# Four adjacency columns packed in one bf16 number ahead of the transposes of the first layer's attention

### What is the reference?

```python
def _L0_gnn_ref(x, adj, W, a_origin, a_dst):
    mx = jnp.einsum('nf,hfd->hnd', x, W)
    s_i = jnp.einsum('hnd,hd->hn', mx, a_origin)
    t_j = jnp.einsum('hnd,hd->hn', mx, a_dst)
    logits = s_i[:, :, None] + t_j[:, None, :]
    masked = jnp.where(adj[None] > 0, logits, neg_inf)
    attn = jax.nn.softmax(masked, axis=-1)
    out_h = jnp.einsum('hij,hjd->hid', attn, mx)
...
h = jnp.maximum(_layernorm(x, axis=-1), 0.0)
x = x + _L0_gnn_ref(h, adj, W, a_origin, a_dst)
h = jnp.maximum(_layernorm(x, axis=-1), 0.0)
x = x + _L1_gnn_ref(h, adj, Wks, Wqs, Wvs, Wo)   # masked by the same adj
```

### What was edited?

The columns are cut into four quarters of W = 1024. VectorE packs them: it starts from `(rows > 0) * 2` of the last quarter in bf16, adds `rows > 0` of the next quarter, doubles, and so on; with the second doubling 128 is added, so that the four bits come to stand at fixed places of the bf16 number's mantissa. TensorE transposes 8 blocks in place of 32, into a PSUM tile of two buffers. VectorE unpacks from PSUM, read as 16-bit integers: four shifts with a mask of bits, which leave 0x4000, the number 2.0 in bf16, or 0 in `colsT`. The sums are thus doubled above and below the division, and the bound in the final test is halved. ScalarE, which no longer copies, makes the mask from `colsT` with half the scale. VectorE's order within a tile is now unpack (next tile), pack (two tiles ahead), diagonal of the mask (this tile), finish (this tile).

```diff
+    BITS = 4
+    NG = NT // BITS
+    W = NG * P
+    FOLDS = 2 * BITS - 3
+    LEAD = 128.0
+    TWO = 0x4000
...
-        rows01 = s.sb("rows01", [P, 2, N], BF16)
+        packed = s.sb("packed", [P, 2, W], BF16)
...
-        psT = s.ps("psT", [P, 4, 1024], BF16)
+        psT = s.ps("psT", [P, 2, W], BF16)
...
                     if not last:
-                        sp.wait_ge(cast, t + 1)
+                        sp.wait_ge(packed_ready, t + 1)
...
             def turn(t, k):
-                pe.wait_ge(cast, t + 1)
-                for g in range(NG):
-                    pe.wait_ge(cols_ready, NG * t + g + 1)
-                    for j in range(TG):
-                        col = (g * TG + j) * P
-                        last = nc.tensor.transpose(psT[:, g, j * P:(j + 1) * P], rows01[:, k, col:col + P], c.ident_bf[:])
-                    last.then_inc(turned, 1)
+                pe.wait_ge(packed_ready, t + 1)
+                for j in range(NG):
+                    last = nc.tensor.transpose(psT[:, k, j * P:(j + 1) * P], packed[:, k, j * P:(j + 1) * P], c.ident_bf[:])
+                last.then_inc(turned, 1)
...
-                    act.wait_ge(summed, t + 1)
-                    act.wait_ge(masked, t + 1)
-                    for g in range(NG):
-                        act.wait_ge(turned, NG * t + 2 * NG + g + 1)
-                        nc.scalar.activation(colsT[:, k, g * TG * P:(g + 1) * TG * P], psT[:, g, 0:TG * P], ACT.Copy).then_inc(cols_ready, 1)
+                    act.wait_ge(cols_ready, BITS * t + BITS)
+                    act.wait_ge(mask_out[k], (t - k) * 8 + 16)
+                    nc.scalar.activation(mask[:, k, :], colsT[:, k, :], ACT.Copy, scale=-MASKED / 2.0, bias=MASKED).then_inc(raised, 1)
...
-            def cast_rows(t, k):
+            def pack_rows(t, k):
+
                 dve.wait_ge(rows_in[k], (t - k) * 8 + 16)
-                dve.wait_ge(turned, NG * t + NG)
-                nc.vector.tensor_scalar(rows01[:, k, :], rows[:, k, :], 0.0, None, ALU.is_gt).then_inc(cast, 1)
-
-            def make_mask(t, k):
-
-                dve.wait_ge(cols_ready, NG * t + 2 * NG)
-                dve.wait_ge(mask_out[k], (t - k) * 8 + 16)
-                nc.vector.tensor_scalar(mask[:, k, :], colsT[:, k, :], -MASKED, MASKED, ALU.mult, ALU.add).then_inc(raised, 1)
+                dve.wait_ge(turned, t + 1)
+                nc.vector.tensor_scalar(packed[:, k, :], rows[:, k, (BITS - 1) * W:], 0.0, 2.0, ALU.is_gt, ALU.mult).then_inc(folded, 1)
+                for n, b in enumerate(range(BITS - 2, -1, -1)):
+                    dve.wait_ge(folded, FOLDS * t + 2 * n + 1)
+                    add = nc.vector.scalar_tensor_tensor(packed[:, k, :], rows[:, k, b * W:(b + 1) * W], 0.0, packed[:, k, :], ALU.is_gt, ALU.add)
+                    if b == 0:
+                        add.then_inc(packed_ready, 1)
+                    else:
+                        add.then_inc(folded, 1)
+                        dve.wait_ge(folded, FOLDS * t + 2 * n + 2)
+                        nc.vector.tensor_scalar(packed[:, k, :], packed[:, k, :], 2.0, LEAD if b == 1 else 0.0, ALU.mult, ALU.add).then_inc(folded, 1)
+
+            def unpack(t, k):
+
+                dve.wait_ge(turned, t + 3)
+                dve.wait_ge(summed, t + 1)
                 dve.wait_ge(raised, t + 1)
+                bits = psT[:, k, :].bitcast(U16)
+                for b in range(BITS):
+                    nc.vector.tensor_scalar(colsT[:, k, b * W:(b + 1) * W].bitcast(U16), bits, 14 - b, TWO, ALU.logical_shift_left,
+                                            ALU.bitwise_and).then_inc(cols_ready, 1)
+
+            def raise_diagonal(t, k):
+                dve.wait_ge(raised, t + 3)
                 diag = mask[:, k, ds(t * P, P)]
                 nc.vector.tensor_tensor(diag, diag, c.diag_mask[:], ALU.max).then_inc(masked, 1)
...
+                    if not (last and k == 1):
+                        unpack(t + 1, 1 - k)
                     if not last:
-                        cast_rows(t + 2, k)
-                    if not (last and k == 1):
-                        make_mask(t + 1, 1 - k)
+                        pack_rows(t + 2, k)
+                    raise_diagonal(t, k)
                     finish(t, k)
 
-            cast_rows(0, 0)
-            cast_rows(1, 1)
-            make_mask(0, 0)
+            pack_rows(0, 0)
+            pack_rows(1, 1)
+            unpack(0, 0)
...
-            link(nc.vector.tensor_scalar(good[:, 0:NT * H], rsum[:].rearrange("p t g h -> p (t g h)"), 256.0 / E_MOST, None, ALU.is_le))
+            link(nc.vector.tensor_scalar(good[:, 0:NT * H], rsum[:].rearrange("p t g h -> p (t g h)"), 128.0 / E_MOST, None, ALU.is_le))
```

More of the change, by code:

```diff
@@ L32 @@
 BF16 = mybir.dt.bfloat16
+U16 = mybir.dt.uint16
 ALU = mybir.AluOpType
@@ L497, in gat_attention @@
     NT, H, dh, HG, N = sh.NT, sh.H, sh.dh, sh.HG, sh.N
-    TG = 8
-    NG = NT // TG if NT >= TG else 1
-    TG = NT // NG
+    BITS = 4
[4 more added lines that the diff above has]
+    TWO = 0x4000
+    assert NT % BITS == 0
     with ExitStack() as ctx:
@@ L518, in gat_attention @@
         x_in = [s.sem(f"x_in{k}") for k in range(2)]
-        cast = s.sem("cast")
+        folded = s.sem("folded")
+        packed_ready = s.sem("packed_ready")
         turned = s.sem("turned")
@@ L562, in _ @@
         def _(pe):
-            pe.sem_inc(turned, 2 * NG)
+            pe.sem_inc(turned, 2)
             pe.sem_inc(summed, 2)
             def turn(t, k):
-                pe.wait_ge(cast, t + 1)
-                for g in range(NG):
-                    pe.wait_ge(cols_ready, NG * t + g + 1)
-                    for j in range(TG):
-                        col = (g * TG + j) * P
-                        last = nc.tensor.transpose(psT[:, g, j * P:(j + 1) * P], rows01[:, k, col:col + P], c.ident_bf[:])
-                    last.then_inc(turned, 1)
+                pe.wait_ge(packed_ready, t + 1)
+                for j in range(NG):
+                    last = nc.tensor.transpose(psT[:, k, j * P:(j + 1) * P], packed[:, k, j * P:(j + 1) * P], c.ident_bf[:])
+                last.then_inc(turned, 1)
             def step(i, last):
@@ L579, in step @@
                         turn(t + 1, 1 - k)
-                    pe.wait_ge(cols_ready, NG * t + 2 * NG)
+                    pe.wait_ge(cols_ready, BITS * t + BITS)
                     pe.wait_ge(x1_ready, t + 1)
@@ L594, in _ @@
         def _(act):
-            act.sem_inc(cols_ready, NG)
             def step(i, last):
@@ L609, in _ @@
         def _(dve):
+            dve.sem_inc(raised, 2)
             dve.sem_inc(masked, 2)
```

### Where does the old version spend its time?

How to read it: one execution, slowest core, us unless ns; L and a number is a source line. 1 busy time by engine, 2 the same in 40 slices (tenths; PEclk the granted TensorE clock), 3 DMA queues, 4 the chain that set the end, 5 groups by cost and what they waited for, 6 DMA issues and landing times. The chain is left out here.

```text
span 3133.0 us, 86361 instructions
## 1 busy us (share of the span) xinstructions
PE 2892.8 (92%) x34480; PEld 1703.2 (54%) x34480; DVE 2027.4 (65%) x2874; ACT 2023.7 (65%) x2616; POOL 64.1 (2%) x105
## 2 busy tenths in 40 slices
PE   5979999987998699999899999899999989999989
PEld 2568888874443345555455555445545545555544
DVE  5543334433332588788687887777878868888854
ACT  3622222214332589898798898888988968889941
POOL 0000000001000000000000000100000000000000
PEclk9989999998999899999899999999999989999989
DMA  3056666646323723113711311722113441311245
GB/s 124 0 192 234 234 229 225 224 164 183 121 87 102 182 56 79 46 46 74 169 46 46 86 49 46 170 54 64 46 47 89 103 96 46 89 46 46 49 158 170
DMA packets 132103, 337.66 MB, mean 108 GB/s; under 512 B 44448, under 2 KB 69024, under 8 KB 113376
## 3 DMA queue, kind: packets, MB, share of 16 engines
q1 hardware_dynamic: 118784, 285.58, 30.5%
q0 software_dynamic: 13024, 47.45, 6.7%
HBM read 249.04 MB, written 83.95 MB: 106 GB/s over the span
## 5 line engine op out<-in xcount | busy, mean ns | idle before, releaser
L1737 DVE TENSOR_TENSOR at_plo<-at_e,at_phi 128x1024 f16<-128x1024 f32 x1024 | 1254.7, 1225 | 280.6 <-ACT at_phi L1703 277.3
L1701 ACT ACTIVATE at_e<-at_psS 128x1024 f32<-128x1024 f32 x1024 | 1049.7, 1025 | 308.9 <-PE at_psS L1654 308.9
L1668 PEld LDWEIGHTS at_psO<-at_v,at_phi 128*128 128x128 f16 x8192 | 722.1, 98 | 441.6 <-issue 404.8
L1668 PE MATMUL at_psO<-at_v,at_phi 128*128 128x129 f16 x8192 | 878.8, 224 | 7.2 <-ACT at_o L1719 5.5
L1669 PE MATMUL at_psO<-at_v,at_plo 128*128 128x65 f16 x8192 | 841.1, 195 | 0.0
L1669 PEld LDWEIGHTS at_psO<-at_v,at_plo 128*128 128x128 f16 x8192 | 736.6, 99 | 0.0
L1643 PE MATMUL at_psS<-at_qa,at_ks 128*128 128x512 f16 x2048 | 622.5, 386 | 114.8 <-issue 76.7
L1703 ACT ACTIVATE at_phi<-at_psS 128x640 f16<-128x640 f32 x1024 | 715.9, 699 | 0.0
L585 PE MATMUL ga_psO<-l_emx,ga_colsT 128*128 128x260 f16 x4096 | 459.1, 273 | 0.0
L1734 DVE CAST at_phi<-at_e 128x384 f16<-128x384 f32 x1024 | 363.2, 355 | 137.6 <-ACT at_e L1701 132.2
L585 PEld LDWEIGHTS ga_psO<-l_emx,ga_colsT 128*128 128x128 bf16 x4096 | 393.8, 96 | 58.0
(11 more groups left out here) (115 smaller groups left out, 1407.3 us busy)
## 6 DMA issues: line engine op xcount, KB each, us to landing
ga_rows<-in_adj SPq DMA_DIRECT2D x32, 2048.0 KB, 9.2
at_v<-v_parts SPq DMA_DIRECT2D x32, 1032.0 KB, 11.0
mask_tiles<-ga_mask SPq DMA_DIRECT2D x32, 1024.0 KB, 11.0
at_mask<-mask_tiles POOLq DMA_DIRECT2D x64, 512.0 KB, 12.4
at_ks<-k_high SPq DMA_DIRECT2D x32, 512.0 KB, 5.9
at_ks<-k_low SPq DMA_DIRECT2D x32, 512.0 KB, 7.3
at_kd<-k_high SPq DMA_DIRECT2D x32, 512.0 KB, 8.6
v_parts<-qkv_v SPq DMA_DIRECT2D x64, 129.0 KB, 2.1
```

The lines of the kernel that those rows point to most:

```text
L1668: nc.tensor.matmul(o_cols, phi[:, x, qc], v[:, k, kt * VC:(kt + 1) * VC], start=first and q % OB == 0, stop=False, skip_group_check=True)
L1701: nc.scalar.activation(e[:, x, :], psS[:, par, :], ACT.Exp, scale=scale / W_SCALE).then_inc(high_done, 1)
L1737: nc.vector.tensor_tensor(plo[:, x, :], e[:, x, :], phi[:, x, :], ALU.subtract).then_inc(lo_done, 1)
```

### What were the times without the change?

| | before |
|---|---|
| median of three runs | 3136.7 us (3128.11 to 3139.22) |
| the profiled execution | 3134.56 us, span 3133.0 us |
| TensorE busy | 2892.8 us (92%) |
| VectorE busy | 2027.4 us (65%) |
| ScalarE busy | 2023.7 us (65%) |
| sums of this stage, L585 | 459.1 us of TensorE, x4096, first at 185.4 us, last at 696.0 us |
| transposes of this stage, L572 | 64.1 us of TensorE, x1024 |
| TensorE busy, 350 to 450 us | 99.96 us, granted clock 1.00 |
| VectorE busy, 350 to 450 us | 37.69 us |
| ScalarE busy, 350 to 450 us | 22.63 us |

### Faster or slower?

Change in run time: +2.8%.

The changed kernel takes 3219.24 us (3217.91 to 3222.74, four runs) against 3133.39 us for the kernel before, measured beside it. The ratio is 1.0277, with a 95% interval of 1.0257 to 1.0297. That is slower by 86 us, inside the range of the prediction; the profiled executions have spans of 3217.6 and 3133.0 us.

The account below looks back on a forecast made before the run. The prediction took the serial loop through VectorE and the adjacency load, 17.6 us a tile, as the bound: 1.7 x 30 = 51 us plus some 9 us at the start, giving 3197 us, range 3162 to 3235 us.

Parts of the forecast that it names:

- a second loop through VectorE and the load: In the changed stage before the change: VectorE's cast recurs after 15.89 us, as long as TensorE's 15.98 us between neighbouring tiles' sums.
- the packing takes 5.5 us: On VectorE, per tile, in place of the 2.29 us cast: 5.5 us; cast, mask and diagonal together took 3.8 us.
- the unpacking takes 4.7 us and costs nothing: On VectorE: about 4.7 us of unpacking falls into the wait for the adjacency rows and costs nothing.
- the load gives back 0.5 us: At the adjacency load: very first rows took 7.8 us from issue to cast, so the load is let give back 0.5 us.
- TensorE waits: In the changed stage: the loop takes 17.6 us a tile, and TensorE, at about 14.9 us, waits.
- the loop gets 2.2 us longer: In VectorE's loop: packing with the diagonal takes 5.9 us where cast, mask and diagonal took 3.8, so 2.2 us more.
- 9 us at the start: Ahead of the first sum: the two packings and the unpacking add some 9 us.
- The terms as listed: VectorE's packing: cast of 1024 f32 elements 0.62 us, three mixed adds 1.2 each, two bf16 doublings 0.37 each, waits 0.4.
- the later stages are untouched: Behind the changed stage: the change leaves the later stages untouched; no added time is put there.
- The way to the other side: Mixed adds at 0.6 us, load in 8 us: TensorE's 14.9 us rules, 3105 us; faster by over 0.5% given 0.08.

### Why was the prediction right about the direction and the stage, and wrong about the rest of the kernel?

The measured time, 3219 us against 3133 us, has two causes of nearly equal size. About 48 us are from the changed stage: VectorE's packing lengthens a serial loop from 16.1 to 17.5 us a tile. About 36 us are from the second layer's attention, where TensorE's loop came to stand 202 instructions earlier in its program: 35 us more of waits at the loop's 14 returns. The forecast of 3197 us knew only the first.

1. Forecast: a second loop through VectorE and the load is as long as TensorE's work on a tile. Right, and it decided whether the stage got slower or faster. The loop runs from the rows' arrival through VectorE's work, the first steps of finish and the issue of the load, to the next arrival. With the load issued as soon as its buffer was packed, and all else of the change kept, the tile fell to 14.6 us and the kernel took 3135.0 us in place of 3219 us. With the packing made 1.46 us longer, the kernel took 3260.4 us.

2. Forecast: the packing takes 5.5 us. Right: it runs from 356.90 to 362.30 us, 5.4 us, with 1.23 us for each mixed add, which takes an f32 and a bf16 operand. The Trainium skill (VectorE: DVE Perf Modes, "The perf-mode tier table") has `tensor_tensor` at one element a cycle with f32 operands, and a plain `tensor_scalar` at up to four with bf16. The trace agrees, with 1.23 us for a mixed add of 1024 elements and 0.43 us for a doubling of as many, though the mixed add is a `scalar_tensor_tensor`.

3. Forecast: the unpacking takes 4.7 us and costs nothing. That it costs nothing was right: with the unpacking issued twice the kernel took 3221.2 us, 2 us more than without. The size was too high: four shifts took 2.48 us. The 4.7 us is four operations at about the 1.2 us of a mixed add. The same page ("Why PSUM operands drop a tier") gives two a cycle as the most for 16-bit data from PSUM, and the measured 0.62 us for 1024 elements agrees.

4. Forecast: the load gives back 0.5 us, and TensorE waits. Right: from issue to landing it is 8.6 us at the median, where it was 9.2, and TensorE waits some 3 us a tile. With the diagonal of the mask done ahead of the packing, so that the mask's store goes out behind the load again, the load took 9.1 us; the chain ahead of it was half a microsecond shorter, and the kernel's time did not change, 3219.2 us.

5. Forecast: the loop gets 2.2 us longer, and 0.5 go back, so 1.7 us over 30 tiles, 51 us, and 9 us at the start. Mis-sized. The terms as listed (0.62, three of 1.2, two of 0.37, 0.4 of waits) add up to 5.4 us, with the diagonal to 5.6 and not 5.9, so by them the loop gets 1.8 us longer and not 2.2. Measured, VectorE's part of the loop grew by 2.0 us a tile, from 6.75 to 8.76 us, and the load gave back 0.6 us: 1.4 us a tile. The stretch of sums grew by 44.1 us, and its start moved by 4.2 us (by 5.8 us with only dead matmuls added to the program). Of the difference from 9, the quicker unpacking gives 2.2 us by an estimate from its two sizes; the rest is not accounted for. The stage was put at 60 us and cost 48.

6. Forecast: the later stages are untouched. This step failed. Their instructions are the same, but the second layer's attention took 2008.4 us in place of 1971.9 us. With 101 matmuls that are never executed put into TensorE's program behind the changed stage, so that the loop of 3,422 instructions started again at instruction 6,321, it took 1973.3 us and the kernel 3178.5 us. With 27 such matmuls in the kernel before, it took 2007.7 us and that kernel 3169.9 us in place of 3132 us. TensorE's waits for "issue" (for nothing that the profile shows) at the scores were 17 with 77 us in the two kernels with the first place, and 28 with 109 and 112 us in the two with the second. In each of these waits a 16 KB packet of instructions is fetched.

7. The way to the other side: the mixed adds run at twice the rate and the load lands in 8 us, for 3105 us. It did not come: the adds took 1.23 us and the load 8.6 us. TensorE had the time that it needed, 14.9 us a tile (14.6 with the load issued early); only the loop stood before it.

The range held the time in part by luck: a stage put 12 us too high made up for a third of the 36 us left out, and the centre was still 22 us low.

### What carries over to other kernels?

Where an engine is busy all the time, look for a serial loop of the same length through another engine and a transfer before counting what the busy engine saves: here 1.4 us less on TensorE came to 1.4 us more a tile, until the load was issued earlier. And when a change adds or removes instructions on an engine, compare the later stages too, at the returns of loops with long bodies; matmuls in a branch that is never taken tell a loop's place in the program apart from everything else.

### What did the runs show of the hardware that was not expected?

- Instructions that are never executed change the time. 54 more of them on TensorE ahead of a loop of 3,422 made the kernel before 1.3% slower, and 202 more made the changed one 1.3% faster (3219.2 to 3178.5 us). At 11 of the 14 returns of the loop, ScalarE's wait for scores went from 2.6 to 3.7 us up to 5.5 to 6.4 us; where TensorE had one wait of 3.55 us in one place, it had two, of 2.74 and 2.42 us, in the other.
- The trace has the packets of a DMA queue for instructions, 16 KB each. In the kernels before and after and in the two with dead matmuls, every one of these waits (17, 28, 17 and 28) has such a packet in it, which lands 1.2 to 1.8 us before TensorE's next matmul. With the loop in its first place an ordinary return waits for one such packet, in the other for two, with one matmul between them.
- Moves of the loop's start by -202 and by +54 instructions gave the same. They differ by 256, which fits a period of 256 instructions or a part of it; other places were not tried, so a period is not shown. Counted in 256s from the first instruction of the built program, the slow place (6,119 or 6,375) leaves 25 instructions to the next multiple, but only one matmul ran between the two waits. So that count does not tell where the second packet begins.
- TensorE's granted clock, 1.00 from 350 to 450 us before, was 0.97 in this window after, where TensorE had waits of 3 us a tile, and 1.00 again in the kernel with the early load, where it was busy throughout. Sums of one tile took 16.02 us, in place of 14.35, after such a wait. With the transposes, 0.62 us, that is still below the 17.5 us of the loop through VectorE.
